# 32-head attention in a six-stage decoder: every step of its pipeline written out in place of a loop on the engines

## The chip, the cores and the metric

The kernel runs on one core of a Trainium2 chip. The metric is the device time in microseconds of one execution. Three executions of the kernel before took 2690.77, 2690.73 and 2687.52 us; the median is 2690.73. Engines are called TensorE (PE in the rows; PEld is its weight load), VectorE (DVE), ScalarE (ACT), GpSimd (POOL) and SyncE (SP).

## The reference

Two decoder layers over x of 16 x 256 x 256, in float32. Each layer is a self mixer, a cross attention and a feed forward, each followed by a residual and a layer norm: differential 32-head attention, cross attention, top-2 of 8 experts; then a state-space block, causal cross attention, and a feed forward with LoRA experts. The change touches only the first, cut to what matters:

```python
qkv = x @ Wqkv
q = qkv[..., :2*Hx].reshape(Bx, 2*NQ, Sx, HD)          # 32 heads of 16
k, v = ...                                              # 8 heads each, repeated
scores = where(causal, einsum('bhqd,bhkd->bhqk', q, k) / sqrt(HD), -inf)
aw = softmax(scores).reshape(Bx, NQ, 2, Sx, Sx)
aw = aw[:, :, 0] - lam * aw[:, :, 1]
attn = einsum('bhqk,bhkd->bhqd', aw, v) * (1 - LAMBDA_INIT)
y = transpose(attn @ Wproj)
x = layernorm(x + y @ Wproj)
```

## The kernel before

`decoder` runs the stages one behind the other; each is a function with a block of five instruction streams (SP, TensorE, ScalarE, VectorE, GpSimd) tied together by semaphores. The names of tiles in the trace begin with the stage: self, cross, moe and moee, ssm, causal, ffn.

The first stage is `self_attention`. It is a software pipeline over the 16 sequences of the batch. One step `t` does, beside each other, work on several sequences: it loads `x_tok` of t+4, projects q, k and v of t+3, sorts the heads of t+2 after a trip through DRAM, takes the row maxima of t+1, does the scores, exponentials and weighted sums of t (half of them for t+1, `LAG`), and ends the output and the layer norm of t-1. Each step is a loop in Python over i = 0 to 15 (`PAIRS`), which emits for each pair of heads the score matmuls (`scores`, line 1268), the matmuls for the maxima (`max_scores`, line 1249 and the helper at line 88), and every second i the weighted sums (`weighted`, line 1293). On ScalarE the exponential of line 1366 follows each pair; at i = 14 line 1456 writes `y_hi`. On VectorE the maxima are taken at lines 1503 and 1504. The score bank is single, so `scores` of a pair waits for the exponential of the pair before it (`prob_ready`).

A `Step` says where in time its body stands. With an integer `j` it knows the number of the step, `has(d)` says whether sequence t+d exists, and every semaphore value is a constant. Inside a loop on the engines `j` is the loop's register: `has` is always true, and semaphore values are worked out on the engine.

Steps run from t = -3 to 16. The helper `batches` (line 64) writes the first 6 steps (-3 to 2) out, puts two bodies into a loop `eng.Fori` (line 70) of 4 turns for t = 3 to 10, and writes t = 11 to 16 out. Each of the five engines has a loop of its own; nothing binds them but the semaphores. `batches` is also called by the cross and causal attention (line 360), the experts (line 1790) and the last feed forward (line 3274), each with its own bounds: the attention's loops turn 4 times, the experts' 17 and the feed forward's 5.

Of the kernel before, what the change touches and what calls it, by code (L numbers as in the profile page):

```python
# [25 lines left out]
B = 16  # L26
# [37 lines left out]
def batches(eng, body, first, last, peel_head, peel_tail, count=B):  # L64

    lo, hi = first + peel_head, last + 1 - peel_tail
    pairs = (hi - lo) // 2
    for t in range(first, lo):
        body(Step(0, t, count))
    with eng.Fori(0, pairs) as j:  # L70
        body(Step(j, lo, count))
        body(Step(j, lo + 1, count))
    for t in range(lo + 2 * pairs, last + 1):
        body(Step(0, t, count))
# [881 lines left out]
def self_attention(nc, stage, x_in, x_out, weights, w_out, lambdas, coef_parts, lambda_init, lasting, aside, ahead):  # L956
# [12 lines left out]
    with ExitStack() as stack:  # L969
# [99 lines left out]

            return (0, i + LAG) if i < LAG else (1, i - LAG)  # L1070

        run = lambda eng, body: batches(eng, body, -3, B, 6, 5)
        block = m.block()

        @block.sync
# [2524 lines left out]
def decoder(nc, a, out):  # L3600
# [4 lines left out]
    with ExitStack() as stack:  # L3605
# [17 lines left out]
        def fill_slots(sp, st):  # L3623

            sp.dma_start(slots[st.at(0)], a["zeros"]).then_inc(slots_filled, 16)

        self_attention(nc, "self", a["x"], mid[0], a["self_w"], a["self_wo"], a["lambdas"], a["coef_parts"],
                       LAMBDA_INIT, lasting, fill_slots, cross_ahead)
        back = ahead_of_use.sb("back", [P, 2 * KT * FF + FF // P * D])
# [112 lines left out]
```

## Time and profile before

| what | value |
|---|---|
| median of 3 executions | 2690.73 us (2687.52 to 2690.77) |
| the profiled execution's own time | 2702.13 us |
| its span, first to last instruction | 2700.4 us |
| mean granted TensorE clock | 0.933 |
| DMA traffic, mean | 135 GB/s |
| self stage in the trace | about 0 to 672 us |

The profile records one execution. A row of the timeline gives the start in us from the span's start, the duration in us, the engine, the line, the operation, output and input with shapes, and how many instructions of that kind were merged; in brackets the idle time of the engine before it and what ended it. "issue" means that no releaser is seen. [...]

### The profile page before, as it was taken

How to read it: one execution, taken by the hardware profiler on the slowest of the kernel's cores; microseconds unless marked ns; L12 is line 12 of the kernel's file. 1: busy time of each engine (PE TensorE's matmuls, PEld its weight loads, DVE VectorE, ACT ScalarE, POOL GpSimd, SP SyncE). 2: the span in 40 equal slices, each digit the busy share in tenths (PEclk: the TensorE clock that was granted, in tenths of full speed). 3: DMA queues.
4: the chain of work that ended last, by engine and by line, in shares of the span. 5: the costliest groups of instructions: out<-in, count | busy, mean ns of one | idle time of the engine just before them, and what ended most of it. 6: DMA issues, size and time to landing. Idle time of an engine off the chain costs nothing. (4 is left out here: it accounts for less than half of the span.)

```text
span 2700.4 us, 64172 instructions
## 1 busy us (share of the span) xinstructions
PE 2359.3 (87%) x23480; PEld 1977.8 (73%) x23480; DVE 1950.1 (72%) x3223; ACT 1423.8 (53%) x2223; POOL 1619.5 (60%) x1937
## 2 busy tenths in 40 slices
PE   5999999998698986988999984888995899987998
PEld 5777777776566656988999983777775667656998
DVE  3677776776488973536888866999984488875776
ACT  2566656665366653324556654566562466653333
POOL 3677666764467752175666656777664488863443
PEclk9899999999699987999999997999996799988999
DMA  8566565651798951135666653011001888841111
GB/s 206 132 154 163 144 140 144 159 129 33 215 223 220 230 131 36 41 114 194 224 219 222 226 173 112 28 44 48 21 13 56 222 211 224 215 119 41 49 57 51
DMA packets 227284, 363.44 MB, mean 135 GB/s; under 512 B 51968, under 2 KB 156416, under 8 KB 219520
## 3 DMA queue, kind: packets, MB, share of 16 engines
q1 hardware_dynamic: 207392, 281.32, 39.3%
q0 software_dynamic: 17376, 78.13, 8.5%
q8 instruction: 147, 2.41, 0.4%
q10 hardware_dynamic: 2304, 1.05, 0.2%
q14 instruction: 65, 0.53, 0.1%
HBM read 231.72 MB, written 133.69 MB: 135 GB/s over the span
## 5 line engine op out<-in xcount | busy, mean ns | idle before, releaser
L1366 ACT ACTIVATE self_probs<-self_score_ps 128x768 f32<-128x768 f32 x256 | 208.2, 813 | 199.2 <-PE self_score_ps L1268 197.3
L1582 POOL TENSOR_SCALAR_AFFINE_SELECT self_probs<-self_probs 128x512 f32<-128x512 f32 x256 | 168.5, 659 | 174.5 <-ACT self_probs L1366 174.5
L1503 DVE TENSOR_REDUCE self_neg_max<-self_max_ps 128x2 f32<-128x256 f32 x256 | 108.1, 422 | 178.5 <-PE self_max_ps L88 178.5
L647 ACT ACTIVATE cross_probs<-cross_score_ps 128x1024 f32<-128x1024 f32 x128 | 131.2, 1025 | 101.6 <-PE cross_score_ps L545 100.1
L745 DVE TENSOR_REDUCE cross_neg_max<-cross_max_ps 128x4 f32<-128x1024 f32 x128 | 154.7, 1212 | 39.9 <-PE cross_max_ps L524 39.8
L1504 DVE TENSOR_REDUCE self_neg_max<-self_max_ps 128x2 f32<-128x512 f32 x256 | 174.5, 682 | 0.0
L2294 POOL TENSOR_TENSOR moee_h_lo<-moee_h,moee_h_hi 128x512 fp32r<-128x512 f32 x78 | 112.5, 1443 | 92.1 <-ACT moee_h_hi L2031 91.3
L739 DVE TENSOR_REDUCE causal_block_max<-causal_max_ps 128x6 f32<-128x768 f32 x128 | 120.9, 946 | 56.1 <-PE causal_max_ps L88 55.6
L3589 POOL TENSOR_TENSOR ffn_g_lo<-ffn_g_full,ffn_g_hi 128x512 fp32r<-128x512 f32 x64 | 82.2, 1284 | 129.5 <-ACT ffn_g_hi L3475 116.5
L2031 ACT ACTIVATE moee_h_hi<-moee_h 128x512 fp32r<-128x512 f32 x110 | 69.6, 633 | 167.6 <-DVE moee_h L2197 159.4
L647 ACT ACTIVATE causal_probs<-causal_score_ps 128x768 f32<-128x768 f32 x128 | 103.6, 810 | 98.9 <-PE causal_score_ps L545 98.8
L2197 DVE TENSOR_TENSOR moee_h<-moee_u_ps,moee_silu 128x512 f32<-128x512 f32 x110 | 75.5, 687 | 104.8 <-PE moee_u_ps L81 46.9
L1268 PE MATMUL self_score_ps<-self_q_stack,self_k_stack 49*128 49x128 f32 (+1 forms) x1024 | 129.8, 332 | 18.7 <-issue 9.0
L79 PE MATMUL moee_g_ps<-moee_x_hi,moee_in_hi 128*128 128x256 f32 x440 | 131.3, 298 | 12.8 <-issue 6.9
L2237 POOL DMA_INDIRECT x_tiles<-kept_x,moek_slot x64 | 67.9, 1061 | 116.4 <-issue 103.0
L81 PE MATMUL moee_y_ps<-moee_out_hi,moee_h_lo 128*128 128x256 f32 x440 | 125.6, 285 | 2.1 <-issue 1.7
L79 PE MATMUL moee_u_ps<-moee_x_hi,moee_in_hi 128*128 128x256 f32 x440 | 126.7, 288 | 0.7 <-issue 0.7
L80 PE MATMUL moee_g_ps<-moee_x_lo,moee_in_hi 128*128 128x256 f32 x440 | 125.9, 286 | 1.3 <-issue 1.3
L81 PE MATMUL moee_g_ps<-moee_x_hi,moee_in_lo 128*128 128x256 f32 x440 | 125.7, 286 | 1.4 <-issue 1.4
L81 PE MATMUL moee_u_ps<-moee_x_hi,moee_in_lo 128*128 128x256 f32 x440 | 126.1, 287 | 0.4 <-issue 0.4
L80 PE MATMUL moee_u_ps<-moee_x_lo,moee_in_hi 128*128 128x256 f32 x440 | 126.1, 287 | 0.4 <-issue 0.3
L80 PE MATMUL moee_y_ps<-moee_out_lo,moee_h_hi 128*128 128x256 f32 x440 | 125.2, 285 | 1.3 <-issue 1.3
(507 smaller groups left out, 9493.7 us busy)
## 6 DMA issues: line engine op xcount, KB each, us to landing
self_q<-self_q_split SPq DMA_DIRECT2D x48, 512.0 KB, 3.6
self_q_raw<-self_q SPq DMA_DIRECT2D x32, 768.0 KB, 8.1
cross_stacks<-cross_qk SPq DMA_DIRECT2D x64, 384.0 KB, 6.5
causal_stacks<-causal_qk SPq DMA_DIRECT2D x64, 384.0 KB, 6.5
moe_y_tiles<-lasting_y_out SPq DMA_DIRECT2D x55, 256.0 KB
mid<-lasting_y_out SPq DMA_DIRECT2D x48, 256.0 KB, 2.2
x_tiles<-zeros SPq DMA_DIRECT2D x16, 624.0 KB, 5.0
moee_xT<-x_tiles SPq DMA_DIRECT2D x39, 256.0 KB
```

What stands on the lines that cost most here:

```text
L79: pe.matmul(out, a[0], b[0], start=start, stop=False, **kw)
L80: pe.matmul(out, a[0], b[1], start=False, stop=False, **kw)
L81: return pe.matmul(out, a[1], b[0], start=False, stop=stop, **kw)
L647: nc.scalar.activation(probs[i // 2][:, a, :, lo:], score_ps[:, :, lo:], ACT.Exp, scale=HD ** -0.5).then_inc(prob_ready, 1)
L739: last = dve.tensor_reduce(block_max[:, :, col % 4, :], bank[:, :, 0:3 * P].rearrange("p a (j t) -> p a j t", t=P), AX.X, ALU.max, negate= ...
L745: last = dve.tensor_reduce(neg_max[p][:, tile, :, col % 4, :], bank[:].rearrange("p a (q k) -> p a q k", q=QT), AX.X, ALU.max, negate=True)
L1268: last = pe.matmul(score_ps[:, ab, j * S + k * P:(j + 1) * S], k_stack[p][rows, tile, k * P:(k + 1) * P], q_stack[rows, 4 * tile + c, k * P:],
L1366: nc.scalar.activation(probs[g % 4][:, a, :, P:], score_ps[:, :, P:], ACT.Exp, scale=HD ** -0.5).then_inc(prob_ready, 1)
L1503: dve.tensor_reduce(neg_max[:, tile, :, c, 0:1], bank[:, :, 0:P], AX.X, ALU.max, negate=True)
L1504: dve.tensor_reduce(neg_max[:, tile, :, c, 1:2], bank[:, :, S:2 * S], AX.X, ALU.max, negate=True).then_inc(max_kept, 1)
L1582: pool.affine_select(diagonal, diagonal, [[0, 2], [0, 2], [1, P]], ALU.is_ge, zero, base=0, channel_multiplier=-1).then_inc(prob_masked, 1)
L2294: pool.tensor_tensor(h_lo[p][f][:].rearrange("p j s -> p (j s)"), h[f][:], h_hi[p][f][:].bitcast(F32).rearrange("p j s -> p (j s)"), ALU.s ...
```

## The change

In `self_attention` the call of `batches` is replaced by a loop in Python over all steps, t = -3 to 16, each with a constant number. No `Fori` is left in this stage: on each engine the two loop bodies that ran four times become eight bodies that run once. Each step's work, its order and its semaphores stay. `batches` and the other stages are as before.

```diff
@@ -1069,7 +1069,10 @@
 
             return (0, i + LAG) if i < LAG else (1, i - LAG)
 
-        run = lambda eng, body: batches(eng, body, -3, B, 6, 5)
+        def run(eng, body):
+            for t in range(-3, B + 1):
+                body(Step(0, t))
+
         block = m.block()
 
         @block.sync
```

## Rows read from the trace of the kernel before

**Rows 1.** The page, busy time, share and instructions of each engine.

```profile
PE 2359.3 (87%) x23480; PEld 1977.8 (73%) x23480; DVE 1950.1 (72%) x3223; ACT 1423.8 (53%) x2223; POOL 1619.5 (60%) x1937
```

**Rows 2.** TensorE's waits, 237 to 472 us: total us, times, longest us.

```profile
PE self_score_ps L1268 <- issue: 9.0, 3, 3.2
PE self_out_ps L1293 <- ACT self_comb L1374: 3.2, 6, 0.5
```

**Rows 3.** ScalarE's timeline, line 1456, once per step, t = 2 to 11.

```profile
196.42 0.59 ACT L1456 ACTIVATE self_y_hi<-self_misc 128x512 fp32r<-128x512 f32 x1
...
233.18 0.59 ACT L1456 ACTIVATE self_y_hi<-self_misc 128x512 fp32r<-128x512 f32 x1
...
269.94 0.59 ACT L1456 ACTIVATE self_y_hi<-self_misc 128x512 fp32r<-128x512 f32 x1
...
311.64 0.59 ACT L1456 ACTIVATE self_y_hi<-self_misc 128x512 fp32r<-128x512 f32 x1
...
348.40 0.59 ACT L1456 ACTIVATE self_y_hi<-self_misc 128x512 fp32r<-128x512 f32 x1
...
389.81 0.59 ACT L1456 ACTIVATE self_y_hi<-self_misc 128x512 fp32r<-128x512 f32 x1
...
426.57 0.59 ACT L1456 ACTIVATE self_y_hi<-self_misc 128x512 fp32r<-128x512 f32 x1
...
469.02 0.59 ACT L1456 ACTIVATE self_y_hi<-self_misc 128x512 fp32r<-128x512 f32 x1
...
505.78 0.59 ACT L1456 ACTIVATE self_y_hi<-self_misc 128x512 fp32r<-128x512 f32 x1
...
542.54 0.59 ACT L1456 ACTIVATE self_y_hi<-self_misc 128x512 fp32r<-128x512 f32 x1
```

**Rows 4.** TensorE's timeline at three changes of turn and between two written steps.

```profile
270.84 0.86 PE L1293 MATMUL self_out_ps<-self_probs,lasting_ones 128*32 128x256 f32 x16
274.86 0.49 PE L1268 MATMUL self_score_ps<-self_q_stack,self_k_stack 49*128 49x128 f32 x4 [3.16 <-issue]
...
349.30 0.86 PE L1293 MATMUL self_out_ps<-self_probs,lasting_ones 128*32 128x256 f32 x16
353.04 0.50 PE L1268 MATMUL self_score_ps<-self_q_stack,self_k_stack 49*128 49x128 f32 x4 [2.88 <-issue]
...
427.46 0.86 PE L1293 MATMUL self_out_ps<-self_probs,lasting_ones 128*32 128x256 f32 x16
431.27 0.79 PE L1268 MATMUL self_score_ps<-self_q_stack,self_k_stack 49*128 49x128 f32 x4 [2.94 <-issue]
...
543.44 0.86 PE L1293 MATMUL self_out_ps<-self_probs,lasting_ones 128*32 128x256 f32 x16
544.23 0.50 PE L1268 MATMUL self_score_ps<-self_q_stack,self_k_stack 49*128 49x128 f32 x4
```

**Rows 5.** ScalarE's timeline before the first change of turn.

```profile
270.42 0.81 ACT L1366 ACTIVATE self_probs<-self_score_ps 128x768 f32<-128x768 f32 x1
```

**Rows 6.** Stretches: length; busy (x) PE, PEld, DVE, ACT, POOL; PEclk, DMA share, GB/s.

```profile
277.00:280.50 3.50, 3.50 (x44) 1.84 (x42) 1.68 (x4) 0.94 (x2) 3.42 (x5) 0.54 0.73 157
546.00:549.50 3.50, 3.50 (x61) 2.56 (x60) 3.05 (x8) 2.09 (x4) 3.37 (x5) 1.00 0.75 143
```

**Rows 7.** DMA queues (packets, MB, share), 315 to 393, 509 to 583, 820 to 930 us.

```profile
q8 instruction: 10, 0.16, 1.0%
...
q8 instruction: 9, 0.15, 1.0%
...
q14 instruction: 3, 0.02, 0.1%
...
q14 instruction: 1, 0.01, 0.0%
```

**Rows 8.** Stretches of two steps, this stage and the next; columns as rows 6.

```profile
509.00:583.00 74.00, 72.64 (x1075) 55.67 (x1076) 56.42 (x102) 47.97 (x75) 51.81 (x67) 1.00 0.62 148
820.00:857.40 37.40, 33.79 (x366) 24.87 (x366) 33.48 (x55) 25.07 (x37) 27.08 (x37) 1.00 0.88 226
```

## Prediction

> **What bounds the kernel now.** The page comes first. TensorE is busy 2359.3 us of the span, 87% [rows 1], so what matters is whether it ever stands still in the stage that is edited, the 32-head attention, which fills about the first quarter of the span. The second view is TensorE's own list of waits for the part of that stage that runs as loop code. It has one entry that is not waiting for another engine: the score matmuls of line 1268, 9.0 us in three waits, with the releaser given as "issue" [rows 2]. The third view is a beat: the ACTIVATE of line 1456 writes y_hi once per step, near the step's end, so the distance between two of its starts is the length of a step. The ten starts shown belong to t = 2 to 11 [rows 3]. Nine distances follow: 36.76, 36.76, 41.70, 36.76, 41.41, 36.76, 42.45, 36.76, 36.76. Six are equal to the last digit; three are longer, and they are those into t = 5, 7 and 9, the first step of the second, third and fourth turn of the loop (it holds t = 3 to 10, two a turn). In a step of 36.76 us TensorE hardly rests; I take that as the pace the stage can hold.
>
> **Where the three long steps lose their time.** The fourth view is TensorE's order of instructions around the change of turn [rows 4]. In a written step the last weighted matmuls start at 543.44 and the next score matmuls at 544.23, 0.79 us later. At the three changes of turn the same pair is 4.02 (270.84 to 274.86), 3.74 (349.30 to 353.04) and 3.81 us (427.46 to 431.27) apart. Above the 0.79 that is 3.23 + 2.95 + 3.02 = 9.20 us. No engine is late there: the score matmul needs the exponential before it, which started at 270.42 and took 0.81, so it was there at 271.23, 3.6 us ahead of the matmul [rows 5]. So the hole is TensorE's own. The long steps exceed the beat by 4.94 + 4.65 + 5.69 = 15.28 us, so 6.08 us lie behind the holes. The fifth view says what they are: in the 3.5 us from 277.0 the granted clock was 0.54, and in the same part of a written step 1.00 [rows 6]. [...]
>
> **Why the hole is there.** The sixth view is the DMA list by stretch, which has the instruction queues as kinds of their own [rows 7]. Over the loop's second turn (315 to 393) q8 brings 10 packets of code; over two written steps (509 to 583) it brings 9. In the loop of the next stage, 820 to 930, q8 is not in the list at all: that loop turns without fetching. The stretch view gives the sizes [rows 8]: TensorE runs 1075 matmuls and 1076 weight loads in two steps of this stage, 366 and 366 in two steps of the next. So this stage's loop body is too large to stay in the engine, each branch back has to have its first code brought again, and the tenth packet is that one. I infer that from the counts; no row names the wait.
>
> [...]
>
> **The change part by part.**
> - Removed: four turns of a loop on each of five engines. Entering costs nothing in the rows (into t = 3: 36.76), nor does leaving it (into t = 11: 36.76). The three branches back cost 15.28 us, all of it on the path, because every engine of the stage waits for TensorE's scores.
> - Removed too: the sums on registers that turn the loop's counter into semaphore values. A second step of a turn has them all and takes 36.76, as a written step does. They are hidden beside TensorE's matmuls: 0, and 0 if that cover went, since both kinds of step are timed whole. The ends from the nearest rows are -0.01 and +0.01 us per step.
> - Added: six more steps of code on each engine (the loop's two bodies become eight). Nothing more is executed. The code must be brought once. For TensorE this is what it does now in loop and written step alike, less one packet a turn. For the others it is new: the second turn of the loop has no packet on q14, two written steps have three [rows 7]. Eight written steps make 12 in place of the 3 that two bodies need, so 9 more, behind running work. Lower end 0: the written steps with these packets take 36.76. Upper end: each of them holds its engine as long as the dearest hole, 3.23, on the path: 9 x 3.23 = 29.1 us. I take 0, as the written step is the very thing that is added.
> - Moved: nothing on any queue. The conditions of a step (what exists at its edges) are all true for t = 3 to 10, so the order on SP, ACT and POOL queues stays. Waits become constants in place of registers, none is added.
> - What is late next once the holes are gone: the written step itself, whose beat TensorE sets, with single waits for ScalarE of at most 0.5 us [rows 2]. It is not shortened.
>
> **The sum.** The profiled execution took 2702.13 us, its span was 2700.4, and 1.7 lie around it. 2702.13 - 15.28 = 2686.85 us. The median of the timed runs is 2690.73, 11.40 below the profiled execution. I carry this distance over: 2686.85 - 11.40 = 2675.45, 0.57% less.
>
> **The rivals.**
> - A, only the holes' own time comes back. The 6.08 us of low clock are not lost with the holes but appear elsewhere, because every later stage starts at another moment against the clock's own changes. For it: behind the three holes lie 1.71, 1.70 and 2.67 us (4.94 - 3.23, 4.65 - 2.95, 5.69 - 3.02), though the third hole is no longer than the first, so the price of a drop depends on its moment. Against it: no drop stands in any written step of rows 3. Time 2690.73 - 9.20 = 2681.5.
> - B, the change does not do what it says: the hole is no matter of the branch, and comes back once in two steps as code arrives. Then the three stay: 2690.7. For it, only that no row names the wait. Against it: t = 3, 10 and 11 are fed by the same queue and have no hole. [...]
> - C, slower: the other four engines pay for their code. The mechanism is the 9 added q14 packets above. At the price of 3.23 each the time is 2690.73 - 15.28 + 29.1 = 2704.5; it is slower than before from 15.28 / 9 = 1.7 us a packet. Against it: three such packets fall in 509 to 583 and the beat stays.
> - D, slower or equal: the code of all later stages moves, and a later loop that turns without fetching now starts to refetch. Four later stages have such a loop, with three or more changes of turn each, so one that starts costs some 15.3 us and takes the gain away (2690.7), and two give 2706.0; more than one decides for slower. Against it: the next stage's loop has 732 matmuls and loads, a third of 2151 [rows 8], and wherever the limit lies between, a shift by less than one packet of code hardly reaches it.
>
> **How the numbers follow.** Forecast 0.79, A 0.09, B 0.05, C 0.04, D 0.03. What a measurement of this kernel can tell from no change is about 0.2%, 5.4 us. Forecast and A are faster by more (0.88, of which I give back 0.01 for scatter), B and half of D lie within it, C and the other half are slower: 0.87, 0.07, 0.06. The range: if each change of turn costs as much as the third, 3 x 5.69 = 17.1 come off, 2673.6; the three timed runs span 3.25 us, so down to 2670. Upward it takes in A at 2681.5 and half that spread: 2683. The dear ends of C and D are left out with B, 0.12 in all; the remainder is scatter.
>
> **What would show it.** Right: y_hi starts 36.76 apart from t = 1 to 12; no "issue" wait of 3 us on line 1268; the pair of rows 4 always 0.79 apart; granted clock 1.00 from 240 to 580; q8 at 9 packets in any two steps; more q14 packets there. The stage ends 15 us earlier, and the later stages have their old lengths. Wrong: a hole of 1 us or more in a newly written step, on TensorE (B) or first on ACT, DVE or POOL (C); a new q8 packet per turn in a later loop (D); or a right first stage whose gain is eaten by longer stretches at the low clock later (A).

## The result and the profile after

| | before | with all steps written out |
|---|---|---|
| median, first chip | 2689.63 us (4 executions) | 2671.62 us (4 executions) |
| profiled execution's own time | 2702.13 us | 2671.63 us |
| span | 2700.4 us | 2669.9 us |
| first to last `y_hi` of the stage (t = 0 to 15) | 546.91 us | 532.75 us |

The ratio is 0.9937, with a 95% interval of 0.9914 to 0.9960: 18.0 us less between the medians, where 15.3 was forecast. (The prediction had three executions of the kernel before, with a median of 2690.73; the fourth moved it.) The spans of the two profiled executions differ by 30.5 us, so they hold more than the change did; of that below.

TensorE's waits in the stretch of rows 2, of the kernel after (total us, times, longest us): the entry of line 1268 with "issue" is gone, and only the one for ScalarE is left, as it was.

```profile
PE self_out_ps L1296 <- ACT self_comb L1377: 3.2, 6, 0.5
```

The beat of rows 3, from ScalarE's timeline of the kernel after (start, duration, what), t = 3 to 8 and then, behind the dots, the first and the last of the stage. The five distances are 36.76, 36.76, 36.77, 36.76 and 36.77 us; there is no long one into t = 5 and 7 any more, and the other starts give none either.

```profile
233.61 0.60 ACT L1459 ACTIVATE self_y_hi<-self_misc 128x512 fp32r<-128x512 f32 x1
270.37 0.59 ACT L1459 ACTIVATE self_y_hi<-self_misc 128x512 fp32r<-128x512 f32 x1
307.13 0.60 ACT L1459 ACTIVATE self_y_hi<-self_misc 128x512 fp32r<-128x512 f32 x1
343.90 0.59 ACT L1459 ACTIVATE self_y_hi<-self_misc 128x512 fp32r<-128x512 f32 x1
380.66 0.60 ACT L1459 ACTIVATE self_y_hi<-self_misc 128x512 fp32r<-128x512 f32 x1
417.43 0.59 ACT L1459 ACTIVATE self_y_hi<-self_misc 128x512 fp32r<-128x512 f32 x1
...
123.32 0.59 ACT L1459 ACTIVATE self_y_hi<-self_misc 128x512 fp32r<-128x512 f32 x1
656.07 0.60 ACT L1459 ACTIVATE self_y_hi<-self_misc 128x512 fp32r<-128x512 f32 x1 [6.72 <-PE self_misc L81]
```

TensorE's timeline of the kernel after at the first former change of turn, which answers to rows 4: the pair is 0.79 us apart (271.27 to 272.06) in place of 4.02.

```profile
271.27 0.86 PE L1296 MATMUL self_out_ps<-self_probs,lasting_ones 128*32 128x256 f32 x16
272.06 0.50 PE L1271 MATMUL self_score_ps<-self_q_stack,self_k_stack 49*128 49x128 f32 x4
```

By stretches (columns as in rows 6), kernel after: over the length of the former loop, and right behind that pair. The granted clock is a share of the full clock; in the traces of this study it stands at 1.00 or at 0.50, the lower level, and a value between them is a mean over a stretch. It is 1.00 in both stretches here, where rows 6 had 0.54 behind the hole.

```profile
237.00:472.00 235.00, 231.77 (x3417) 177.84 (x3415) 179.39 (x326) 153.07 (x236) 163.11 (x211) 1.00 0.65 156
272.00:275.50 3.50, 3.50 (x61) 2.54 (x58) 3.47 (x6) 2.26 (x4) 2.31 (x5) 1.00 0.03 7
```

The DMA list of the kernel after for 311 to 385 us, two newly written steps, against rows 7: 9 packets of code for TensorE in place of 10, and three for the other engines where the loop had none. They cost nothing, since the beat holds at 36.76 us. Whose code a queue brings is told by the two runs below that write out a part: with TensorE's steps alone, q8 has 143 packets in the whole kernel and q14 65, with the others' alone 147 and 73; the kernel before has 147 and 65.

```profile
q8 instruction: 9, 0.15, 0.9%
...
q14 instruction: 3, 0.02, 0.1%
```

```profile
L70 PEldq COMPARE_BRANCH  x4: 83/3582/3827, 270.7 to 506.6; - x4
...
L70 PEldq COMPARE_BRANCH  x30: 76/208/249, 814.1 to 2645.8; - x30
...
L70 PEldq COMPARE_BRANCH  x30: 76/208/229, 795.5 to 2615.2; - x30
```

The three branches back of the stage began at 270.74, 349.20 and 427.37 us and took 3.83, 3.55 and 3.61 us; each ended 0.3 us ahead of the late score matmul of rows 4. The fourth, which was not taken, took 0.08. The branches of the four other engines took 0.04 to 0.07 us each. So a row does name the wait, which the prediction took to be missing: TensorE's sequencer stands in the branch.

**A third of the 30.5 us.** In the experts' stage GpSimd issues 64 scatters. Their first and last, on its timeline, are 96.37 us apart in the profiled execution before and 85.71 after.

```profile
1131.62 1.36 POOL L2237 DMA_INDIRECT x_tiles<-kept_x,moek_slot  x1 [88.64 <-issue]
...
1227.99 0.96 POOL L2237 DMA_INDIRECT x_tiles<-kept_x,moek_slot  x1 [0.30 <-issue]
```

```profile
1114.09 1.37 POOL L2240 DMA_INDIRECT x_tiles<-kept_x,moek_slot  x1 [87.93 <-issue]
...
1199.80 0.96 POOL L2240 DMA_INDIRECT x_tiles<-kept_x,moek_slot  x1 [0.30 <-issue]
```

Whether these 10.7 us belong to the change could only be told by profiling the kernel before again. Another 4.8 us lie between the last `y_hi` of the stage and the last `x_hi` of the cross attention (275.1 us before, 270.3 after).

### The profile page after: what moved, and what is told of

Read it like the earlier page. It is cut to its first block and busy times, and to the rows that moved or that the text cites. A ratio compares the mean times of both kernels' runs of the same rounds, so it can differ in the third digit from the quotient of the medians.

```text
span 2669.9 us, 63255 instructions
## 1 busy us (share of the span) xinstructions
PE 2341.5 (88%) x23480; PEld 1968.6 (74%) x23480; DVE 1950.1 (73%) x3223; ACT 1423.5 (53%) x2223; POOL 1619.4 (61%) x1937
## 5 line engine op out<-in xcount | busy, mean ns | idle before, releaser
L79 PE MATMUL moee_y_ps<-moee_out_hi,moee_h_hi 128*128 128x256 f32 x440 | 125.4, 285 | 0.7 <-DVE moee_out_lo L2152 0.7
```

The costliest lines, as they stand in the source:

```text
L79: pe.matmul(out, a[0], b[0], start=start, stop=False, **kw)
```

## The experiments

The theory on trial: TensorE's loop body has too many instructions to stay in the engine, so each branch back waits for its target's code, and the low clock follows from that hole. Its rivals: any engine's branch costs, at any size; or the hole is something else that a loop does. "Stage" below is the time from the first to the last `y_hi`. Every ratio is to the kernel before as timed beside that run, on the same chip. Runs without a ratio are one execution each.

**Controls: both kernels again.** No edit.

> The kernel before once more, as a control. Theory: the self stage repeats itself (y_hi distances of 36.76 us but for some 41.7, 41.4 and 42.5 at t = 5, 7, 9, within 1 us each), while two stretches that differed between the two profiled kernels vary on their own: the 64 scatters of line 2237 in the experts' stage (99.3 us from first to last in the kernel before, 88.6 us in the changed one) and the low clock at the border of self and cross stage. If these vary from run to run, the scatters here take some 89 us and the profiled execution about 2690 us. Rival: they belong to the kernel before and come back as 99 us and 2702 us; then the change has gained time there too.

> The changed kernel once more, as a control. Theory: y_hi distances of 36.76 us from t = 1 to 12 again, scatters of line 2237 in some 89 us, 2671 to 2672 us. If the clock at the border of self and cross stage is chance, the time from y_hi of t = 15 to the first cross x_hi (13.38 us in the changed kernel, 13.97 before) and on to the cross stage's steady steps varies by a few us from the first profile; if it hangs on where the stage ends, it repeats within 1 us.

Before, again: distances into t = 5, 7, 9 of 41.85, 41.14 and 42.34 us, stage 546.57 (546.91 in the first profile), scatters in 85.11 us from the first start to the last (the expectation's 99.3 and 88.6 are 96.4 and 85.7 so counted), the profiled execution 2689.66 us. After, again: stage 532.72, as 532.75; scatters 85.12; 2678.26 us. So the stage repeats itself within 0.4 us, and the long scatters were an accident of one profiled execution: in the thirteen other profiles of this study they took 85.1 to 87.2 us, whichever kernel. The 6.6 us between the two executions after lie outside the stage's steady part: 3.3 before its first `y_hi`, 2.8 between its last `y_hi` and the last `x_hi` of the cross attention.

**One engine, or the four others.** The first writes out TensorE's steps alone, the second all but TensorE's:

```diff
+        def written(eng, body):
+            for t in range(-3, B + 1):
+                body(Step(0, t))
...
-            run(pe, body)
+            written(pe, body)
```

> Only TensorE's steps are written out; SP, ScalarE, VectorE and GpSimd keep their loops of four turns. Theory (TensorE's large loop body must be fetched again at each branch back): no hole at any change of turn, all distances 36.76 us, 2671.6 us as the full change, ratio to the kernel before 0.993. Rival 1 (each engine's branch costs, they run in parallel): holes of some 3 us stay, moved to ScalarE or VectorE, 2685 to 2690 us. Rival 2 (half and half): one to two us per turn stay, 2675 to 2680 us.

Ratio 0.9951 (0.9935 to 0.9967), stage 533.30 us: the whole gain but 0.6 us. Distances at the three changes of turn were 36.95, 36.91 and 36.94. So what the loops of the four other engines cost together is 0.15 to 0.19 us a turn, and the large part of rival 1, and rival 2, are out.

> The other half: TensorE keeps its loop, the four other engines are written out. Theory: the three holes stay as they are (distances 41.7, 41.4, 42.5 within 1 us), 2689.6 us, ratio 1.000 within 0.002. Rival 1: the holes shrink by a third or more, under 2685 us. Rival 3 (code of the other engines is dear when written out): slower than the kernel before by several us, with waits on ScalarE or VectorE in newly written steps.

Ratio 1.0008 (0.9998 to 1.0018), stage 546.31 us, distances 41.22, 42.34 and 41.53. The holes stayed, 2.67, 2.68 and 2.99 us on TensorE's timeline, of which the first is shown, and so did the long branches. The four engines' written code cost nothing that can be measured.

```profile
276.33 0.50 PE L1273 MATMUL self_score_ps<-self_q_stack,self_k_stack 49*128 49x128 f32 x4 [2.67 <-issue]
...
L70 PEldq COMPARE_BRANCH  x4: 83/3344/3572, 272.7 to 508.2; - x4
```

```diff
+            with nc.Fori(0, 4, engines=OrderedEngineSet([eng.engine]), hint_back_edge=eng.engine == nc.tensor.engine) as j:
+                body(Step(j, 3))
+                body(Step(j, 4))
```

> [...]
```profile
L1076 PEldq BRANCH_PREFETCH_HINT  x4: 31/34/45, 199.1 to 420.4; - x4
...
L1076 PEldq COMPARE_BRANCH  x4: 88/344/390, 272.6 to 493.7; - x4
...
q8 instruction: 9, 0.15, 0.9%
```

That it came ahead of the branch is in the times of the q8 packets. In the kernel before, one packet started 6.5 to 6.7 us ahead of each branch back (264.09, 342.64 and 420.88 us), and another behind the branch's own start (271.79, 350.14 and 428.37, so 0.9 to 1.1 us later); the branch ended 2.6 to 2.8 us behind that one. With the hint the packet ahead is there as before (266.06, 339.77 and 413.52 us, 6.5 to 6.6 us ahead of the branches at 272.65, 346.35 and 420.03), none starts while a branch runs, and the next starts 0.7 to 0.8 us behind the branch's end. So the target's code was there before the branch.

This shows that the hole is the fetch of the branch's target. The expectation had not seen what came with it: one new long distance, 41.71 us into t = 11, where the loop ends. TensorE's waits from 237 to 520 us have one entry with "issue", of 3.1 us, and this is the place on its timeline:

```profile
499.86 0.27 PE L1258 MATMUL self_max_ps<-self_k_stack,self_q_stack 48*128 48x256 f32 x1 [3.06 <-issue]
```

This hole lies in the middle of a group of four matmuls, in straight code. It begins at 496.80, 3 us after the last branch (493.70), which was not taken. No wait of the program stands between those four. My reading is that with the loop's head fetched once more, the code behind the loop's end was missing. It rests on this one place, but the code queue fits it: q8 brings a packet from 487.17, 6.5 us ahead of the branch, nothing from 488 to 497 us and one packet from 497.15, where the kernel before has one from 500.15, 6.4 us ahead of its last branch, and no hole behind it. TensorE goes on 2.7 us behind that packet's start, as at the first hole of the kernel before, where the packet starts at 271.79 and the branch ends at 274.57, 2.8 us later. Stage 537.64, so 9.3 of the 14.2 us came back.

**One branch back in place of three.** The loop's body holds t = 3 to 6 and turns twice.

```diff
+        class Far(Step):
+            def at(self, d=0):
+                return self.j * 4 + (self.c + d)
+
+            def nth(self, d=0):
+                return self.j * 2 + (self.c + d) // 2
...
+            with eng.Fori(0, 2) as j:
+                for t in range(3, 7):
+                    body(Far(j, t))
```

> The loop's body holds four steps instead of two and turns twice, so there is one branch back, between t = 6 and t = 7, in place of three. Theory (a fixed price for each branch back out of a large body): only the distance into t = 7 is long, 41.2 to 42.5 us, the others 36.76; two thirds of the gain, some 10 us, 2679 us where the kernel before takes 2689.6. Rival (the price grows with the body's size, as more code must come again): the one hole is twice as long or more, 6 us, distance 46 us or more.

Ratio 0.9965 (0.9947 to 0.9982), stage 538.94 us. One long distance, 42.90 into t = 7, with one hole of 3.1 us in TensorE's waits:

```profile
PE self_score_ps L1284 <- issue: 3.1, 1, 3.1
```

Twice the body, the same hole: the price is one fetch, not the body. 3.1 of the 6.14 us are idle; behind them the clock fell to the lower level for 6.8 us. By estimate, with the pace halved like the clock (0.50), that costs up to 3.4, enough for the rest. 8.0 of the 14.2 us of the stage came back, where two thirds were expected, because this one change of turn was dearer than any of the three.

**A smaller body.** If the size of the body decides, a smaller one must turn without holes. Both kernels leave out work of the stage, so their times are not those of the whole computation and are compared among themselves alone. The first leaves out the mask matmuls (1970 instructions on TensorE by the records of one turn: 940 loads, 940 matmuls, 90 others; the full body has 2226), the second the products with a lower part as well (1762: 836, 836 and 90). The names of the runs come from an earlier estimate of these sizes.

```diff
-                for step in range(2):
-                    for ab in range(2):
-                        last = mask_half(pe, max_ps[i % 2][:, ab, :], identb, mask, ab, step)
```

```diff
+        def product3(pe, out, a, b, start, stop, **kw):
+            return pe.matmul(out, a[0], b[0], start=start, stop=stop, **kw)
```

> The loop stays; the matmuls that add the causal mask to the maxima (helper of line 88) are left out in the self stage, so TensorE's loop body has 256 instructions fewer, some 1950 matmuls, loads and others in place of 2240. Its times are not those of the whole computation. [...] Rival (each branch back costs, at any size): holes of 3 us and q8 packets in each turn.

> As the kernel before it, and of each product of two split factors in the self stage only the product of the upper parts is kept (the two products with a lower part are left out), so TensorE's loop body has some 1740 instructions. Its times are not those of the whole computation. [...] Rival (each branch back costs, at any size): a hole of some 3 us at each change of turn and steps into t = 5, 7, 9 longer by 3 to 5 us.

At 1970 the holes stayed: distances of 40.04, 40.07 and 39.52 against 34.9 inside a turn, 9 q8 packets in every turn, and branches of 4.17, 4.23 and 3.65 us. At 1762 they were gone: no "issue" wait of TensorE in the stage, no q8 packet in turns 2 to 4, and branches back of 0.21 to 0.24 us, as in the later stages. Its branches, and the queues of this kernel from 270 to 440 us:

```profile
L70 PEldq COMPARE_BRANCH  x4: 83/210/244, 253.5 to 458.0; - x4
...
q1 hardware_dynamic: 25336, 27.94, 68.1%
q10 hardware_dynamic: 360, 0.16, 0.5%
```

So the branch back has its price only above a size, and the size lies between 1762 and 1970 instructions. The distances of the small kernel's loop scatter between 32.6 and 34.7, so a price of a few tenths of a us at a change of turn can't be read from them; the next run is its yardstick.

> The same reduced work as the loop of 1762 instructions that turns without fetching (mask matmuls and the products with lower parts left out in the self stage; its times are not those of the whole computation), but all 20 steps written out on all engines. Theory (a branch back of a body that fits costs next to nothing): y_hi of the last step less y_hi of the first (494.9 us in the loop) the same within 3 us. Rival (each branch back costs, at any size): some 10 us shorter.

Stage 490.58 us, against 494.85 in the loop: 4.3 us, more than the 3 I had set for "the same" and less than the rival's 10. Neither has a hole of 3 us; the written one has one "issue" wait of 1.2 us, at 204 us, that has no branch near it. The 4.3 us are not in TensorE's branches, which took 0.21 to 0.24 us. The low clock alone could make them: the loop kernel spent 65.6 us of the stage at the lower level, in 18 stretches, the written one 43.9 us, in 12. At half the pace, again by estimate, the 21.7 us more cost up to 10.9. Whether the loops play a part in when the clock falls stays open.

Next, the body of 1970 instructions with its head laid on the first slot of a block. A block is what one packet brings. From 196 to 490 us, eight written steps of the kernel after, q8 brought 34 packets for 4 x 2178 recorded instructions, so a block holds 256 by estimate:

```profile
q8 instruction: 34, 0.56, 0.9%
```

Room for eight whole blocks would fit both loops, if the 1762 instructions (6.9 blocks) lay on 7 or 8 and the 1970 (7.7) on 9. That is my estimate from these two runs, and the next one tries it.

The edit, which changes TensorE's loop alone:

```diff
+            slot = {eng.engine: 0} if eng.engine == nc.tensor.engine else None
...
+            with nc.Fori(0, 4, engines=OrderedEngineSet([eng.engine]), head_slot=slot) as j:
```

> The loop without the mask matmuls (left out in the self stage; its times are not those of the whole computation) has 1970 instructions on TensorE by its records, 7.7 blocks of 256, and kept its three holes. Here TensorE's loop body begins exactly on a block, so it lies over 8 blocks in place of perhaps 9. Theory (room of 8 whole blocks, all of them usable): no holes, no q8 packets in turns 2 to 4. Rival (one block is always given to what comes next, so at most 7 stay): holes and 9 packets a turn as without the alignment, distances into t = 5, 7, 9 near 40 us.

My theory fell here: the body of 1970 is 7.7 blocks, so it lies on 8, and the holes stayed (40.50, 40.33, 43.68); q8 brought 18 packets from 300 to 450 us, 9 a turn. A fourth hole came, at the entry into the loop (40.58 into t = 3), and the record has a fifth branch of TensorE there, ahead of the first turn. The rows are the packets, that branch, and the first matmul behind it:

```profile
q8 instruction: 18, 0.29, 0.9%
...
L1077 PEldq COMPARE_BRANCH  x1: 3655/3655/3655, 192.1 to 192.1; - x1
...
196.00 0.80 PE L1275 MATMUL self_score_ps<-self_q_stack,self_k_stack 49*128 49x128 f32 x4 [2.98 <-issue]
```

So a branch into the loop from ahead of it costs the same 3 us as one back; that it jumps over padding is my reading. And a body on 8 blocks did not stay. That at most 7 do, one being kept for what comes next, is not shown: 1762 instructions are 6.9 blocks, which lie on 7 only if the body begins within the first 30 slots of a block, and where it begins is not on record.

**The other loops too, and the change timed again.** `batches` is replaced in the same manner in the cross attention, the causal attention and the last feed forward:

```diff
-        run = lambda eng, body: batches(eng, body, -3, B + 1, 6, 6)
+        def run(eng, body):
+            for t in range(-3, B + 2):
+                body(Step(0, t))
```

> The changed kernel, and besides it the loops of the cross attention, the causal attention and the last feed forward written out (the experts' loop stays). These loops have ten changes of turn (3 + 3 + 4). Theory (their bodies fit): at most the 0.15 us a turn that the other engines' branches still cost, 1.5 us, ratio to the kernel before the same as the changed kernel's within 0.002. Rival (each has a hole of 3 us with low clock behind it that the waits do not name): 30 to 50 us faster than the changed kernel. Rival (written code of five engines is dear at the faster pace of these stages): slower than the changed kernel by over 5 us.

> The changed kernel again, timed beside the one with all loops written out on the same chip: ratio 0.993 to 0.996 against the kernel before; self stage from the first to the last y_hi 532.7 us as in its two earlier profiles.

All written: 0.9912 (0.9883 to 0.9941). The change alone, beside it: 0.9921 (0.9903 to 0.9939), stage 532.46 us. The intervals lie over each other; nothing that can be measured in the whole is won. From the first to the last `x_hi` the causal attention took 272.82 us (271.12, 270.07 and 267.94 in the three profiles of the change) and the feed forward 203.94 (206.33, 206.11, 206.53). In all thirteen profiles with the loop in place the feed forward took 206.1 to 207.2 us, so the written one, in its single profile, is some 2 us shorter. There are no holes of 3.

## Why the prediction was right

**The beat, and that written steps hold it: right.** All distances from t = 1 to t = 12 are 36.76 or 36.77 us.

**Three branches back, 15.28 us: right in its mechanism, 1.1 us too large as a term.** The stage became 14.16 us shorter (546.91 - 532.75). Up to t = 12 the whole 15.2 is there; the last step, t = 15, took 25.12 us in place of 24.05. It is a step with a low clock in it. In the change's first profile the granted clock falls at 652.64 and the last `y_hi` starts at 656.07, 3.4 us later; in the kernel before it falls at 669.32, 0.5 us ahead of the last `y_hi`. PEclk is the third from last; the first two rows are the kernel after, the third the kernel before.

```profile
649.00:652.60 3.60, 1.31 (x11) 1.10 (x10) 2.18 (x2) 0.34 (x1) 0.79 (x3) 1.00 0.01 1
652.70:656.00 3.30, 2.87 (x12) 2.63 (x12) 0.00 (x0) 0.00 (x0) 0.29 (x1) 0.50 0.02 5
...
658.00:669.00 11.00, 7.07 (x109) 5.21 (x98) 4.94 (x5) 3.69 (x6) 5.58 (x10) 1.00 0.07 24
```

All ten profiles of the whole computation fit this. The last step took 23.90 us where the clock fell 0.2 us ahead of the last `y_hi` or not before it, 24.05 at 0.5 us, 24.55 at 1.7, 24.81 and 24.88 at 2.3 and 2.4, and 25.11 to 25.13 at 3.1 to 3.4. Why the clock falls earlier there was not found.

The same account gives the term its size. The clock stood at the lower level for 3.41 us at each of the first two changes of turn and for 6.83 at the third, 0.89 of it still inside the hole. At half the pace, by estimate, that is 1.71, 1.71 and up to 2.97 us, against the 1.71, 1.70 and 2.67 that the prediction found behind the holes. So the third turn was the dearest because the low clock lasted longer.

**The cause, inferred from counts: shown.** Four runs hold it up: TensorE alone suffices, the others do nothing, the hint removes the holes with the loop in place, a body of 1762 instructions has none. The prediction's "no row names the wait" was wrong: the branch's own record gives it, 3.55 to 3.83 us in this stage against 0.21 to 0.25 in the later ones. That the tenth packet of a turn is the fetch at the branch is about right: q8 brought 10 in each of turns 2 to 4, and 8 or 9 in two written steps, not always 9. The rows of the kernel before left the size open, between 732 matmuls and loads and 2151; the runs put it between 1762 instructions and 1970. Without a hint the long branches back (3.3 to 4.9 us) are those of loops with packets on q8 in every turn, and the branch into the loop from ahead of it took 3.65 us.

**Register work at 0: right,** as the hinted loop keeps it and has 36.8 to 36.9 us. Of these, 0.15 to 0.19 at each change of turn are left where only the other engines loop, and the prediction had them inside its 15.28.

**Nine added q14 packets at 0 (C): right.** Eight came (73 in the whole kernel in place of 65), and the ratio was 0.9998 to 1.0018 with only those engines written out.

**A, the low clock comes back elsewhere: partly, and only 1.1 us of 6.1,** in the last step, as told above. Here the drops of the border between the first and second stage belong too. Stretches of 52 us from the end of the stage (PEclk is the third from last), in the order before, before again, only the others written out, after, after again:

```profile
666.00:718.00 52.00, 28.32 (x127) 24.20 (x128) 17.48 (x34) 11.44 (x20) 19.73 (x24) 0.53 0.62 182
```

```profile
665.00:717.00 52.00, 28.53 (x128) 24.49 (x129) 17.28 (x34) 11.44 (x20) 19.75 (x24) 0.53 0.63 182
```

```profile
667.00:719.00 52.00, 27.03 (x142) 22.95 (x143) 19.58 (x37) 12.67 (x22) 20.60 (x25) 0.67 0.64 185
```

```profile
652.00:704.00 52.00, 27.11 (x143) 23.29 (x144) 18.77 (x35) 12.67 (x22) 20.43 (x25) 0.67 0.62 184
```

```profile
655.00:707.00 52.00, 27.70 (x140) 23.60 (x141) 18.27 (x34) 12.67 (x22) 20.15 (x25) 0.64 0.61 178
```

Both profiles of the kernel before stand at 0.53, both of the change at 0.64 or more, and from the last `y_hi` to the last `x_hi` of the cross attention it is 275.1 and 275.1 us against 270.3 and 273.0 (273.6 in the third profile). That would be the 18.0 less 14.2. But the kernel that has TensorE's loop and its holes also stands at 0.67, with 271.5 us. So the holes are not what it hangs on; that it is the moment at which the stage ends is a guess that no run tests. Whether the change always wins these 2 to 4 us stays open: on the other chips the ratios with TensorE written out were 0.9951 and 0.9921.

**Later loops that begin to refetch (D): did not happen.** No branch of TensorE behind the first stage took more than 0.23 us in the kernel after, q8 brought 143 packets in the whole kernel in place of 147, and from 801 to 911 us, inside the cross attention's loop, it brought none. Single distances in the causal attention moved by up to 2.2 us either way, but its 16 sequences took 271.1 us against 270.5, and those of the last feed forward 206.3 against 206.6.

**The carried distance of 11.40 us: right, with its reason only found behind it.** It was the long scatters of one execution (10.7 to 11.3 us), not what profiling costs: after, the profiled execution and the median differ by 0.01 us. The forecast of 2675.45 was 3.8 us above the measured 2671.62, inside its range. That it came so near is in part luck: 1.1 us of the sum were too much; the median of the kernel before, with the fourth execution, lay 1.1 lower than the prediction had it; and 3.8 us of the 18.0 lie outside the stage, at the border and later, where the prediction had nothing.

## What to carry to other kernels

Look for a beat: an instruction that occurs once per step, whose distances are equal to the last digit but for one in two, shows the price of a change of turn without any model. Look at the record of the branch itself, and at whether the code queue still brings packets in the second turn; only a body that does not stay pays, and then one fetch a branch, so fewer and longer turns, a hint, or writing out on that one engine all take away most of the price (8.0, 9.3 and 13.6 of the 14.2 us here). A hole on TensorE cost 1.4 to 2.1 times its length here, as the granted clock fell with it, and one profiled execution can hold a 10 us accident elsewhere that has to be kept out of the comparison.

## What the runs showed of the hardware

- A branch of TensorE whose target had to be brought took 3.3 to 4.9 us by its own record, with 2.6 to 4.2 us of idle time on the engine, into a loop or back, for bodies of 1970, 2226 and twice 2226 instructions; the clock then stood at the lower level for 3.4 to 10.2 us at a time. Where the target stayed, a branch back took 0.21 to 0.25 us, and one not taken 0.08.
- A loop body of 1762 instructions stays in TensorE, one of 1970 does not, even when it begins on a block's first slot.
- With the branch hinted it took 0.34 to 0.39 us while the code still came anew in every turn, and a hole of 3.06 us appears behind the loop's end, in straight code.
- The branches of the four other engines took 0.04 to 0.07 us each; their loops together cost 0.15 to 0.19 us a turn.
